# Gated layer input stage: PSUM banks by reading engine, doubled buffers, and four operations moved to ScalarE

## The diff under test

The readers of the projections are split over two banks: W (256 columns) in the first, read by VectorE, and U and V (512 columns) in the second, read by ScalarE. PSUM tiles for the transposes and for the projections are doubled, and so are the transposed rows and the cleaned rows (`ysafe`). ScalarE now does the gate product, the zeros (as a copy of a tile of zeros) and the copies of U and V. TensorE transposes block b+1 ahead of projecting block b. VectorE's order of blocks stays as it was.

```diff
@@ -1672,14 +1672,15 @@
         w3 = sb("w3", [P, KC, 3 * D]); b3 = sb("b3", [1, 3 * D]); al = sb("al", [P, D]); ar = sb("ar", [P, D]); onesS = sb("onesSg", [ST, P], BF16)
         b3S = sb("b3S", [ST, 3 * D], BF16); b3m = sb("b3m", [1, 3 * D], BF16); s_bs = sem("s_bs")
         yb = [sb(f"yb{k}", [P, D]) for k in range(4)]
-        fin = sb("fin", [P, D], U32); nn = sb("nn", [P, D], U32); cl = sb("cl", [P, D]); ysafe = sb("ysafe", [P, D])
+        fin = sb("fin", [P, D], U32); nn = sb("nn", [P, D], U32); cl = sb("cl", [P, D]); ysafe = [sb(f"ysafe{k}", [P, D]) for k in range(2)]; zeros = sb("zeros", [P, D])
         st = sb("st", [P, NB * 6]); mv = sb("mv", [P, NB * 2]); rstd = sb("rstd", [P, NB])
-        xn = [sb(f"xng{k}", [P, D]) for k in range(2)]; xT = sb("xTg", [P, KC * P])
+        xn = [sb(f"xng{k}", [P, D]) for k in range(2)]; xT = [sb(f"xTg{k}", [P, KC * P]) for k in range(2)]
         row = [sb(f"rowg{k}", [P, 2 * D]) for k in range(2)]; us = [sb(f"us{k}", [P, D]) for k in range(2)]
         wf = [sb(f"wf{k}", [P, D]) for k in range(2)]
         wp = [sb(f"wp{k}", [P, 3, D], BF16) for k in range(2)]
         s_wd = [sem(f"s_wd{k}") for k in range(2)]; s_ws = sem("s_ws")
-        p_t = ps("p_tg", [P, 512]); p_a = ps("p_ag", [P, 2, 512])
+        p_t = [ps(f"p_tg{k}", [P, 512]) for k in range(2)]; p_a = [ps(f"p_ag{k}", [P, 2, 512]) for k in range(2)]
+        s_zero = sem("s_zero"); s_gy = sem("s_gy"); s_uv = sem("s_uv")
         s_rs = sem("s_rs"); s_sp = sem("s_sp"); s_spg = sem("s_spg")
         s_w = sem("s_w"); s_yb = [sem(f"s_yb{k}") for k in range(4)]; s_y = sem("s_y"); s_ya = sem("s_ya"); s_st = sem("s_st"); s_var = sem("s_var"); s_std = sem("s_std")
         s_one = sem("s_one"); s_xn = sem("s_xn"); s_t = sem("s_t"); s_tc = sem("s_tc"); s_a = sem("s_a"); s_row = sem("s_row"); s_x = sem("s_x")
@@ -1694,7 +1695,8 @@
                 sp.dma_start(ar[:, :], A["attn_r"].partition_broadcast(P)).then_inc(s_w, 16)
 
                 def back(b, k):
-                    sp.wait_ge(s_row, b * 4 + 4)
+                    sp.wait_ge(s_row, b * 2 + 2)
+                    sp.wait_ge(s_uv, b * 2 + 2)
                     sp.dma_start(C.tab3[ds(b * P, P), :], row[k][:, :]).then_inc(s_rowd[k], 16)
                     sp.dma_start(C.u_d[ds(b * P, P), :], us[k][:, :]).then_inc(s_rowd[k], 16)
 
@@ -1723,7 +1725,7 @@
             def _(gp):
                 def split(b, k):
 
-                    gp.wait_ge(s_row, b * 4 + 2)
+                    gp.wait_ge(s_row, b * 2 + 2)
                     if b >= 2:
                         gp.wait_ge(s_wd[k], 16 * (b // 2))
                     for s in range(3):
@@ -1763,26 +1765,25 @@
             @block.vector
             def _(v):
                 nc.vector.memset(onesS[:, :], 1.0).then_inc(s_one, 1)
+                nc.vector.memset(zeros[:, :], 0.0).then_inc(s_zero, 1)
+
                 def add_experts(b):
 
-                    yk = yb[b % 4]
+                    yk = yb[b % 4]; safe = ysafe[b % 2]
                     x = C.X[:, b * D:b * D + D]
-                    v.wait_ge(s_yb[b % 4], 16 * (b // 4 + 1))
-                    nc.vector.tensor_scalar(yk[:, :], yk[:, :], C.gate[:, b:b + 1], None, ALU.mult).then_inc(s_y, 1)
-                    nc.vector.memset(ysafe[:, :], 0.0).then_inc(s_y, 1)
-                    v.wait_ge(s_y, 8 * b + 2)
+                    v.wait_ge(s_gy, 2 * b + 2)
                     nc.vector.tensor_scalar(fin[:, :], yk[:, :], 0.0, 0.0, ALU.mult, ALU.is_equal).then_inc(s_y, 1)
                     nc.vector.tensor_tensor(nn[:, :], yk[:, :], yk[:, :], ALU.is_equal).then_inc(s_y, 1)
                     nc.vector.tensor_scalar(cl[:, :], yk[:, :], -1e4, 1e4, ALU.max, ALU.min).then_inc(s_y, 1)
-                    v.wait_ge(s_y, 8 * b + 5)
-                    nc.vector.copy_predicated(ysafe[:, :], nn[:, :], cl[:, :]).then_inc(s_y, 1)
-                    v.wait_ge(s_y, 8 * b + 6)
-                    nc.vector.copy_predicated(ysafe[:, :], fin[:, :], yk[:, :]).then_inc(s_y, 1)
-                    v.wait_ge(s_y, 8 * b + 7)
-                    nc.vector.tensor_tensor(x, x, ysafe[:, :], ALU.add).then_inc(s_ya, 1)
+                    v.wait_ge(s_y, 6 * b + 3)
+                    nc.vector.copy_predicated(safe[:, :], nn[:, :], cl[:, :]).then_inc(s_y, 1)
+                    v.wait_ge(s_y, 6 * b + 4)
+                    nc.vector.copy_predicated(safe[:, :], fin[:, :], yk[:, :]).then_inc(s_y, 1)
+                    v.wait_ge(s_y, 6 * b + 5)
+                    nc.vector.tensor_tensor(x, x, safe[:, :], ALU.add).then_inc(s_ya, 1)
                     v.wait_ge(s_ya, b + 1)
                     nc.vector.bn_stats(st[:, b * 6:b * 6 + 6], x).then_inc(s_y, 1)
-                    v.wait_ge(s_y, 8 * b + 8)
+                    v.wait_ge(s_y, 6 * b + 6)
                     nc.vector.bn_aggr(mv[:, b * 2:b * 2 + 2], st[:, b * 6:b * 6 + 6]).then_inc(s_st, 1)
                     v.wait_ge(s_st, b + 1)
                     nc.vector.tensor_scalar(rstd[:, b:b + 1], mv[:, b * 2 + 1:b * 2 + 2], 1e-5, None, ALU.add).then_inc(s_var, 1)
@@ -1791,7 +1792,9 @@
                     v.wait_ge(s_std, b + 1)
                     nc.vector.reciprocal(rstd[:, b:b + 1], rstd[:, b:b + 1]).then_inc(s_rs, 1)
                     v.wait_ge(s_rs, b + 1)
-                    from_step(2, v, s_x, b, b - 1)
+                    if b >= 2:
+                        v.wait_ge(s_x, b - 1)
+                        v.wait_ge(s_t, b - 1)
                     nc.vector.tensor_scalar(xn[k][:, :], C.X[:, ds(b * D, D)], mv[:, ds(b * 2, 1)], rstd[:, ds(b, 1)],
                                             ALU.subtract, ALU.mult).then_inc(s_xn, 1)
 
@@ -1800,15 +1803,12 @@
                     v.wait_ge(s_xn, b + 1)
                     nc.vector.tensor_tensor(x, x, xn[k][:, :], ALU.add).then_inc(s_x, 1)
                     v.wait_ge(s_a, b * 2 + 1)
-                    if not isinstance(b, int) or b >= 2:
+                    if b >= 2:
                         v.wait_ge(s_rowd[k], (b - k) * 16)
-                    nc.vector.tensor_tensor(row[k][:, 0:D], p_a[:, 0, 0:D], al[:, :], ALU.mult).then_inc(s_row, 1)
-                    if not isinstance(b, int) or b >= 2:
+                    nc.vector.tensor_tensor(row[k][:, 0:D], p_a[k][:, 0, 0:D], al[:, :], ALU.mult).then_inc(s_row, 1)
+                    if b >= 2:
                         v.wait_ge(s_sp, b * 5 - 5)
-                    nc.vector.tensor_tensor(wf[k][:, :], p_a[:, 0, 0:D], ar[:, :], ALU.mult).then_inc(s_row, 1)
-                    v.wait_ge(s_a, b * 2 + 2)
-                    nc.vector.tensor_copy(us[k][:, :], p_a[:, 0, D:2 * D]).then_inc(s_row, 1)
-                    nc.vector.tensor_copy(row[k][:, D:2 * D], p_a[:, 1, 0:D]).then_inc(s_row, 1)
+                    nc.vector.tensor_tensor(wf[k][:, :], p_a[k][:, 0, 0:D], ar[:, :], ALU.mult).then_inc(s_row, 1)
 
                 for b in range(NB + 2):
                     if b < NB:
@@ -1822,15 +1822,42 @@
 
             @block.scalar
             def _(act):
-                def front(b, k):
+                def weigh(b):
+                    yk = yb[b % 4]
+                    act.wait_ge(s_yb[b % 4], 16 * (b // 4 + 1))
+                    nc.scalar.activation(yk[:, :], yk[:, :], ACT.Identity, scale=C.gate[:, b:b + 1]).then_inc(s_gy, 1)
+                    if b >= 2:
+                        act.wait_ge(s_ya, b - 1)
+                    nc.scalar.copy(ysafe[b % 2][:, :], zeros[:, :]).then_inc(s_gy, 1)
+
+                def root(b):
                     act.wait_ge(s_var, b + 1)
-                    nc.scalar.activation(rstd[:, ds(b, 1)], rstd[:, ds(b, 1)], ACT.Sqrt).then_inc(s_std, 1)
-
-                def back(b, k):
+                    nc.scalar.activation(rstd[:, b:b + 1], rstd[:, b:b + 1], ACT.Sqrt).then_inc(s_std, 1)
+
+                def turned(b, k):
                     act.wait_ge(s_t, b + 1)
-                    nc.scalar.copy(xT[:, :], p_t[:, 0:KC * P]).then_inc(s_tc, 1)
-
-                skewed(act, NB, 2, front, back)
+                    if b >= 2:
+                        act.wait_ge(s_a, 2 * (b - 1))
+                    nc.scalar.copy(xT[k][:, :], p_t[k][:, 0:KC * P]).then_inc(s_tc, 1)
+
+                def take(b, k):
+                    act.wait_ge(s_a, b * 2 + 2)
+                    if b >= 2:
+                        act.wait_ge(s_rowd[k], (b - k) * 16)
+                    nc.scalar.copy(us[k][:, :], p_a[k][:, 1, 0:D]).then_inc(s_uv, 1)
+                    nc.scalar.copy(row[k][:, D:2 * D], p_a[k][:, 1, D:2 * D]).then_inc(s_uv, 1)
+
+                act.wait_ge(s_zero, 1)
+                weigh(0)
+                for b in range(NB + 2):
+                    if b + 1 < NB:
+                        weigh(b + 1)
+                    if b < NB:
+                        root(b)
+                    if 1 <= b <= NB:
+                        turned(b - 1, (b - 1) % 2)
+                    if b >= 2:
+                        take(b - 2, b % 2)
 
```

(31 more changed lines are left out.)

## What the kernel has to compute

```python
# end of part two (experts); ybuf holds the experts' outputs
y_tok = ybuf[idx, pos_g] * (prb * kept)[:, None]
y = jnp.nan_to_num(y_tok, nan=0.0, posinf=10000.0, neginf=-10000.0)
x = x + y
# start of part three (gated layer)
h = _layernorm(x)          # no scale, no shift
Wh = h @ W_w + W_b
Uh = h @ U_w + U_b
Vh = h @ V_w + V_b
out_src = Wh * attn_l      # gathered by edge later
out_dst = Wh * attn_r
...
x = x + _L1_gnn_ref(h, ...)   # its own result contains "h + ...", so h is added to x as well
```

## Baseline

| what | value |
|---|---|
| time, median of 3 runs | 4544.07 us (4541.66 to 4547.68) |
| profiled execution's own time | 4544.46 us |
| its span | 4542.9 us |
| TensorE matmul busy, whole span | 2906.1 us (64%) |
| VectorE busy, whole span | 2586.2 us (57%) |
| stretch 2320 to 2490 us: VectorE busy | 154.96 of 170 us |
| same stretch: TensorE matmul busy | 121.93 us |
| same stretch: ScalarE / GpSimd busy | 14.38 / 91.94 us |
| same stretch: granted TensorE clock | 0.74 |
| bias matmuls of the stage (L1855, 50 of them) | 21.0 us busy |

### Its profile

The page is one execution under the profiler, slowest core; times in us unless marked ns, Lnnn a source line. Parts: engine busy times, 40 slices in busy tenths (PEclk is TensorE's granted clock), DMA queues, the critical chain, the costliest instruction groups (busy, mean ns, idle before and its releaser), DMA issues. The chain is left out here.

```text
span 4542.9 us, 54803 instructions
## 1 busy us (share of the span) xinstructions
PE 2906.1 (64%) x18773; PEld 1515.8 (33%) x18774; DVE 2586.2 (57%) x5106; ACT 1426.1 (31%) x3206; POOL 1084.8 (24%) x1226
## 2 busy tenths in 40 slices
PE   0896666799978999338967244444434443557795
PEld 0574111333453334225633011111111111157685
DVE  3445888899958999616258244444444444676001
ACT  0344999100010000002110244444434443635231
POOL 0000000000000000020155655555555555400202
PEclk9998888899968999659977566666666666778898
DMA  2300000000010000022324655555555555440112
GB/s 69 94 13 16 1 1 1 29 10 20 3 32 34 11 20 4 3 81 87 93 81 136 176 156 167 167 170 157 167 167 158 164 165 164 123 155 26 52 33 71
DMA packets 220640, 372.03 MB, mean 82 GB/s; under 512 B 80893, under 2 KB 141323, under 8 KB 218722
## 3 DMA queue, kind: packets, MB, share of 16 engines
q0 software_dynamic: 81728, 261.09, 19.6%
q1 hardware_dynamic: 124168, 96.13, 6.8%
q10 hardware_dynamic: 14492, 11.60, 0.8%
HBM read 313.86 MB, written 55.40 MB: 81 GB/s over the span
## 5 line engine op out<-in xcount | busy, mean ns | idle before, releaser
L1907 POOL DMA_INDIRECT strips_G<-tab_d,ixq x882 | 840.9, 953 | 611.2 <-DVE strips_sv L1935 349.0
L999 PE MATMUL dense_p_o<-dense_W,feat 128*32 128x512 f32 (+1 forms) x8400 | 880.6, 543 | 27.0 <-DVE dense_W L941 26.8
L941 DVE SCALAR_TENSOR_TENSOR dense_W<-dense_B,steep,cnt 128x512 f32<-128x512 f32 (+1 forms) x1400 | 848.9, 679 | 60.2 <-PE dense_p_o L999 48.9
L1929 DVE TENSOR_TENSOR strips_tv<-strips_G,strips_p_b 128x1024 f32<-128x1024 f32 x225 | 274.2, 1219 | 685.5 <-remote 671.8
L1980 PE MATMUL strips_p_oT<-identb,strips_ohb 128*96 128x128 bf16 x900 | 127.4, 284 | 739.4 <-DVE strips_ohb L1918 623.7
L999 PEld LDWEIGHTS dense_p_o<-dense_W,feat 128*32 128x32 f32 x8400 | 361.8, 109 | 516.6 <-DVE dense_W L941 230.5
L1980 PEld LDWEIGHTS strips_p_oT<-identb,strips_ohb 128*96 128x96 bf16 x900 | 85.5, 162 | 1039.9 <-DVE strips_ohb L1918 862.9
L2000 PE MATMUL strips_p_sg<-strips_sv,strips_oh 128*32 128x512 f32 x1800 | 349.4, 861 | 123.8 <-issue 67.5
L1935 DVE TENSOR_TENSOR strips_sv<-strips_G,strips_p_s 128x1024 f32<-128x1024 f32 x225 | 274.9, 1222 | 141.6 <-ACT strips_p_s L1962 96.0
L1962 ACT ACTIVATE strips_p_s<-strips_tv 128x1024 f32<-128x1024 f32 x225 | 231.2, 1028 | 375.4 <-DVE strips_tv L1929 207.1
L1371 POOL MEMSET route_up<- 128x128 f32 x1 | 0.2, 205 | 1433.8 <-POOLq L137 1433.8
(11 more groups left out here) (395 smaller groups left out, 3965.5 us busy)
## 6 DMA issues: line engine op xcount, KB each, us to landing
experts_ew<-in_ew SPq DMA_DIRECT2D x16, 1024.0 KB
strips_G<-tab_d,ixq POOLq DMA_INDIRECT x882
dense_B<-rise_d SPq DMA_DIRECT2D x12, 1024.0 KB
dense_Wd<-in_fWd ACTq DMA_DIRECT2D x1, 8192.0 KB
tab_d<-feat SPq DMA_DIRECT2D x50, 128.0 KB, 2.5
tab_d<-gated_in_rowg SPq DMA_DIRECT2D x25, 256.0 KB, 2.0
agg_d<-strips_total SPq DMA_DIRECT2D x25, 256.0 KB
gate_S<-agg_d SPq DMA_DIRECT2D x25, 256.0 KB
```

Source lines behind the costliest of these rows:

```text
L941: o = nc.vector.scalar_tensor_tensor(out=out, in0=rise, scalar=C.steep[:, q * H + h:q * H + h + 1], in1=count, op0=ALU.max, op1=ALU.mult)
L999: m = nc.tensor.matmul(p_o[c % 2][h * MT:(h + 1) * MT, a, 0:n], feat[:, q, h, lo:lo + MT], W[t % 2][:, h, 0:n], start=(q == 0), stop=(q == ...
L1907: gp.indirect_dma_start(out=G[g % RING][:, j, :], out_offset=None, in_=C.tab3[:, :], in_offset=bass.IndirectOffsetOnAxis(ap=C.ixq[:, b * H ...
L1929: nc.vector.tensor_tensor(tv[:, :, :], G[g % RING][:, :, 0:D], p_b[:, :, :], ALU.add).then_inc(s_t, 1)
```

## Measured

About level: a run takes 0.26% more time than it did.

The changed kernel took 4556.12 us (median of 23 runs, 4546.23 to 4566.43) against 4545.17 us for the kernel before (24 runs, 4536.32 to 4552.64): ratio 1.0026, 95% interval 1.0019 to 1.0032. It is slower, by 8.6 to 14.5 us. The profiled execution took 4550.35 us, its span is 4548.4 us; it lies near the lower end of its kernel's runs.

A forecast was written before the change was run, and what follows sets the result against it. VectorE and TensorE, waiting for each other every block, were to bound the stage at 7.05 to 7.25 us a block against 6.64; the 0.4 to 0.6 us lost over 25 blocks adds 10 to 15 us: 4557 us, range 4538 to 4576.

The forecast's parts named there:

- VectorE's own list: Stage of 25 blocks before the change: VectorE's instructions set the pace, one block every 6.64 us.
- The wait: VectorE, normalized rows to first product on W: waits for transposes, W part, bias matmuls and semaphore, 0.06 + 0.44 + 1.43 + 0.28 + 0.06 us.
- The list: VectorE, finiteness test to end of normalized rows: 4.1 to 4.3 us a block, as before.
- The prediction's loop: Each block of the stage: wait, two products and list together take 7.05 to 7.25 us.
- the two products: VectorE's products that read W, started 0.34 us apart: 0.67 us a block.
- The loss of 0.4 to 0.6 us a block: Whole stage: this is lost instead of 1.49 us won, 10 to 15 us over 25 blocks.
- the four operations: Gate product, zeros, copies of U and V leave VectorE: 1.49 us a block taken away.
- The rival: TensorE's transposes and W part hide after all, 1.3 us a block won, 4512 us; chance of faster 0.17.
- The buffers: Second PSUM and SBUF buffers in the stage give nothing while the loop holds.

The follow-up runs named there:

- second pair of traces: Changed kernel and kernel before, each run again without edits on another chip: 4567.64 us (ratio 1.0029) and 4556.4 us (ratio 1.0).

## Looking back

### Why the prediction was right

**The main cause.** The change takes some 1.4 us a block of work off VectorE, but it also makes TensorE transpose block b+1 before it projects block b, and VectorE writes the normalized rows of b+1 directly ahead of its reads of W of block b. So both engines wait for each other in every block. With TensorE's order alone put back, the changed kernel took 4519.7 us and the stage 132.0 us, against 4545.9 and 158.2 for the kernel before: the moved work, with the banks split for it, is worth 26 us. The kernel before with the new order alone took 4647.6 us. In the changed kernel VectorE's idle time ahead of its first product on W was 36.7 us, against 4.1 before.

**What bounds the stage.** The prediction said VectorE's own list, at 6.64 us a block. The engine was right: VectorE was busy for 155 of 170 us, and its wait for TensorE ahead of the copy of U was 0.20 us a block. The figure was too low. It divided the time between the first and the last of 25 starts by 24, and the first two of these intervals are only 3.9 and 4.2 us, since the first steps have less on the list. After them came one of 8.4 us, and then the blocks alternated between 6.53 and 7.12. With the old order put back in the changed kernel, VectorE's list sets the pace again, at 5.82 us.

**The wait.** The prediction summed 0.06 + 0.44 + 1.43 + 0.28 + 0.06, or 2.27 us, from the end of the normalized rows to the first product on W, with the matmuls at the mean granted clock of before, 0.74. It was 1.80 us on average: 1.51 to 1.58 us in 15 of 24 blocks, 2.70 us in four, and in between in five. In a block of the first kind the granted clock over the wait was 1.00 (2404.9 to 2406.4), in one of the second 0.50 (2389.5 to 2392.2). So this term was too large by 0.47 us, for two reasons. The stage ran at a mean clock of 0.84 and not 0.74. And the prediction put the transposes, the W part and its bias matmul end to end, but they overlap: in a block at the full clock their rows list 0.44, 1.03 and 0.27 us, or 1.74 together, and from the start of the first transpose (2404.95) to the end of the bias matmul (2406.36) it is 1.41, since the W part starts 0.28 us after the transposes do. Of the 1.80 us, 0.25 were there before in nearly all blocks, because the addition to x stands there.

**The list.** The prediction took 4.1 to 4.3 us from the finiteness test to the end of the normalized rows, as before. It was 4.64 on average over 22 blocks and 4.9 in 12 of them, which was the second mis-sized term, too small by 0.3 to 0.5 us. The cause is GpSimd, which splits W times attn_r after the second product on W: cast, subtract, cast, subtract, cast. Before, the first subtraction ran beside the copies of U and V, which read PSUM and lost nothing by it (0.42 us with and without it). The second already cost VectorE something then, 0.3 or 0.5 us a block: it fell on the equality test (`nn`, each value against itself) or on the second predicated copy (into `ysafe`). In one block of the kernel before:

```profile
2402.25 0.67 POOL L1734 TENSOR_TENSOR gated_in_wf<-gated_in_wf,gated_in_wp 128x256 f32<-128x256 f32 x1 [0.18 <-POOL gated_in_wp L1731]
2402.30 0.41 DVE L1811 COPY gated_in_rowg<-gated_in_p_ag 128x256 f32<-128x256 f32 x1
...
2403.56 0.67 POOL L1734 TENSOR_TENSOR gated_in_wf<-gated_in_wf,gated_in_wp 128x256 f32<-128x256 f32 x1 [0.18 <-POOL gated_in_wp L1731]
2403.58 0.93 DVE L1775 TENSOR_TENSOR gated_in_nn<-gated_in_yb 128x256 uint32<-128x256 f32 x1
```

The copies are gone from VectorE, so both subtractions now fall on instructions that they slow: in those 12 blocks the clamp (`cl`) and the second predicated copy, 0.80 and 0.82 us. With the two subtractions left out of the changed kernel these took 0.48 and 0.45 us and the list 4.06 us on average. What is left above 3.6 us stands beside GpSimd's casts: the clamp takes 0.48 us beside them and 0.28 where nothing of GpSimd runs; no run left the casts out. The Trainium skill says in "SBUF — State Buffer", section "Who interferes with whom", that a VectorE instruction with two SBUF inputs contends with a GpSimd instruction that reads SBUF, and one with at most one SBUF input, outside its two-port modes, does not; these numbers agree with it for the copies from PSUM, the equality test and the predicated copy. By the same section of the Trainium skill `tensor_scalar` contends only in a two-port mode; that the clamp is in one was not looked into.

**The sum.** The prediction's loop was 7.05 to 7.25 us a block: the wait, 0.67 us for the two products, and the list. Over the 22 blocks between the second and the twenty-fourth normalized rows it measured 1.81 + 0.67 + 4.64, or 7.13 us on average. That it came out inside the range is luck in part, since a wait taken too long and a list taken too short cancelled. The loss of 0.4 to 0.6 us a block did not come out: the same blocks took 6.88 us before and not 6.64, so a block lost 0.25 us (+1.51 for the wait, +0.33 for the slower list, -1.39 for the four operations and the gaps between them, and -0.20 for the wait ahead of the copy of U that is gone with it). The first interval, which waits for nothing yet, gained 0.7 us. The stage grew from 158.2 to 163.1 us, and in a second pair of traces from 158.2 to 162.8, so by 4.6 to 4.9 us, where the prediction had 10 to 15. The kernel grew by 11 us (ratio 1.0026, 1.0019 to 1.0032). The sign and the mechanism are shown; that the time came out within 1 us of the predicted 4557 is luck, since only these 4.6 to 4.9 of the 11 us lie in the stage, where the prediction put all of it.

**What stays open.** Some 4 to 10 us of the measured 8.6 to 14.5. In both pairs of traces the way from the last normalized rows to the next stage's first gather was longer by 0.5 to 0.6 us (19.9 to 20.5, 19.8 to 20.3), and that stage's gathers ran 1.3 and 2.0 us longer. The traces do not show more of it: the spans of the first pair differ by only 5.5 us, and of the 11.9 us of the second pair 3.8 passed before the stage began, in parts that the change leaves alone. In such parts the traces of one kernel differ among themselves by more than the remainder (the gathers of the kernel before ran for 1441.5 and 1453.0 us). With the old order put back, stage and kernel moved by the same 26 us, with no such remainder.

**The rival.** The prediction named as the strongest way to the other side that the transposes and the W part hide after all, for 4512 us. In the change as made they do not. When they are made to hide, by the order of one loop, the kernel is at 4519.7 us: that is a gain of 26 us and not of the 32 that it was priced at, since the list grew from 4.3 to 4.9 us in most blocks at the same time.

**The buffers.** The prediction said that the second PSUM and SBUF buffers give nothing while the loop holds. No run took them away with the new order in place, so this is shown only as far as the two engines wait for each other in spite of them. Without the loop they give nothing: 4519.0 us with single buffers for the transposes, the transposed rows and the projections and the old order, 4519.7 with double ones.

### What to carry to other kernels

When work is reordered on one engine, write the other engine's list for one step beside it and look for the pair "A's output for b+1, then A's read of b's result": if the second engine takes b+1 first, the two wait for each other in every step, as they did here with doubled buffers. Taking work off the busiest engine pays only if no wait moves into its place; look at the idle time ahead of the first instruction that reads the other engine's result. When operations leave an engine, see also which instructions its neighbours' work then falls beside: here it was instructions that GpSimd slows.

### What the runs showed of the hardware

What a VectorE instruction took depended on what GpSimd did beside it. On 128x256 f32, SBUF to SBUF, the clamp took 0.28 us with nothing of GpSimd beside it, 0.48 beside its casts, and 0.80 in 12 blocks of the changed kernel where a subtraction of the same size had started 0.02 us before it. The equality test took 0.42 us alone, 0.62 beside casts and 0.93 where a subtraction started with it (the kernel before); the second predicated copy took 0.45 alone and 0.82 where one had started 0.15 us before. Copies from PSUM beside the same subtraction stayed at 0.42 us. It can also be GpSimd that loses: in 11 blocks of the kernel before, the first predicated copy and a subtraction started together, and the copy took 0.45 us as always and the subtraction 0.95 instead of 0.67.

Shortening the list did not shorten the loop by as much. With the subtractions gone the list fell by 0.58 us a block, but the granted clock of TensorE then alternated between 1.00 and 0.50 from block to block (a wait of 2.70 us in 12 of 24 blocks, against 4 and 5 in the two traces of the changed kernel), and the mean wait rose by 0.37 us. Why the clock fell more often in that kernel is not shown.
